# Graph attention, 16 heads: the magnitudes of heads 8 to 15 taken, stored and fetched one head ahead

### Which function is being tuned?

```python
# x: 2048 x 512, adj: 2048 x 2048 of 0 and 1, H = 16 heads of 32 columns
seq = (x @ W_seq).reshape(N, H, DH)
score1 = jnp.einsum('nhd,d->hn', seq, a1)
score2 = jnp.einsum('nhd,d->hn', seq, a2)
scores = score1[:, :, None] + score2[:, None, :]
scores = jax.nn.leaky_relu(scores, negative_slope=0.2)
scores = scores + (1.0 - adj)[None, :, :] * -65500.0
attn = jax.nn.softmax(scores, axis=-1)
hidden = jnp.einsum('hij,jhd->ihd', attn, seq).reshape(N, D_IN)
hidden = hidden @ W_out + b_out
y = jax.nn.elu(hidden)
out = _layernorm(x + y)
```

### What was edited?

The four partial maxima of heads 8 to 15 are taken in heads 1 and 2, where they were taken in heads 2 and 3. They are joined at tile 14 of head 2, where it was head 3. SyncE stores them and fetches the peaks ahead of the row of head 4, where it was ahead of the row of head 5; at that point it has waited for all masks of head 2, where it was head 3. The vector engine reduces the fetched peaks and makes the powers at tile 11 of head 4, where it was tile 7, and the scale factors at tile 13, where it was tile 10. The split of head 7's values at tile 9 thus comes ahead of both.

```diff
-MAX_AT = {(2, 9): 0, (2, 13): 1, (3, 5): 2, (3, 9): 3}
+MAX_AT = {(1, 9): 0, (1, 13): 1, (2, 9): 2, (2, 13): 3}
...
                 if h >= 2:
                     sp.wait_ge(t_ready, NT * (h - 1))
-                if h == 5:
+                if h == GRP:

                     sp.wait_ge(mx2_ready, 1)
                     sp.dma_start(scratch2.rearrange("o (h p) -> (o p) h", p=P), mx2, allow_slow_non_contiguous=True).then_inc(mx2_stored, 16)
...
-                    if h == 3 and jt == 14:
+                    if h == 2 and jt == 14:
                         dve.wait_ge(mx2_part, 4)
                         dve.tensor_reduce(mx2, mxd.rearrange("p c k -> p k c"), AX.X, ALU.max).then_inc(mx2_ready, 1)
-                    if h == 4 and jt == 7:
+                    if h == 4 and jt == 11:
                         dve.wait_ge(peaks_loaded, 16)
                         dve.tensor_reduce(mx2, peaks.rearrange("p (h q) -> p h q", q=P), AX.X, ALU.max).then_inc(peak_made, 1)
                         dve.wait_ge(peak_made, 1)
                         powers(slice(HALF, H), mx2, 1)
-                    if h == 4 and jt == 10:
+                    if h == 4 and jt == 13:
                         scale_factors(1, slice(HALF, H))
```

### What does the profiler show before the change?

The page is one execution under the profiler, slowest core; times in us unless marked ns, Lnnn a source line. Parts: engine busy times, 40 slices in busy tenths (PEclk is TensorE's granted clock), DMA queues, the critical chain, the costliest instruction groups (busy, mean ns, idle before and its releaser), DMA issues.

```text
span 521.2 us, 15251 instructions
## 1 busy us (share of the span) xinstructions
PE 503.4 (97%) x6744; PEld 456.7 (88%) x6744; DVE 459.6 (88%) x577; ACT 433.7 (83%) x462; POOL 34.8 (7%) x64
## 2 busy tenths in 40 slices
PE   7999999999999989999999999999999999899993
PEld 5788889999999889999999999999999999644542
DVE  3266899998999898999999999999998879988886
ACT  2477899798999887999999999999995989356664
POOL 3000000000000010000000000000000000035444
PEclk9899999999999989999999999999999999999998
DMA  7999995202020411201021120202202040015343
GB/s 258 395 302 344 333 332 142 86 3 82 3 83 2 115 38 55 83 3 82 3 83 31 54 83 3 83 1 83 79 7 82 3 143 3 1 62 159 122 141 122
DMA packets 31617, 53.28 MB, mean 102 GB/s; under 512 B 19392, under 2 KB 20672, under 8 KB 27584
## 3 DMA queue, kind: packets, MB, share of 16 engines
q1 hardware_dynamic: 31000, 51.79, 30.5%
q10 hardware_dynamic: 552, 0.52, 0.3%
HBM read 43.78 MB, written 4.33 MB: 92 GB/s over the span
## 4 chain that ended last, share of the span: by engine, by line
PE 80%; DVE 9%; DMA 4%; ACT 3%; issue 2%; POOL 0%; ACTq 0%; POOLq 0%; DVEq 0%
PE sums L475 35%; PE bank L489 19%; PE sums L568 10%; PE sums L400 6%; PE sums L416 4%; DVE tring L816 3%; ACT tring L614 2%; DVE tring L811 2%; DMA maxima<-Vp 2%; PE sums L387 1%; PE bank L416 1%; PE bank L556 1%; DMA Vp<-in_L_gnn_W_seq_dram 1%; DMA Vp<-maxima 1%; DVE Vp L792 1%
## 5 line engine op out<-in xcount | busy, mean ns | idle before, releaser
L614 ACT ACTIVATE tring<-abc,ab 128x2048 int8<-128x2048 f32 x150 | 292.2, 2019 | 2.0 <-PE sums L475 2.0
L475 PE MATMUL sums<-Vp,tring 128*128 128x132 f16 x4096 | 241.8, 221 | 3.5 <-issue 2.4
L475 PEld LDWEIGHTS sums<-Vp,tring 128*128 128x128 fp8e4 x4096 | 236.9, 98 | 5.5 <-issue 3.5
L816 DVE TENSOR_TENSOR tring<-adj,tring 128x1024 uint32<-128x1024 uint32 (+1 forms) x134 | 155.9, 1174 | 13.6 <-ACT tring L614 9.1
L489 PE MATMUL bank<-Vp,adj 128*128 128x132 f16 x2048 | 127.7, 222 | 2.1 <-DVE Vp L866 2.1
L489 PEld LDWEIGHTS bank<-Vp,adj 128*128 128x128 fp8e4 x2048 | 123.8, 97 | 2.3 <-DVE Vp L866 2.3
L811 DVE TENSOR_SCALAR tring<-abc,ab 128x2048 int8<-128x2048 f32 x90 | 115.5, 1283 | 0.0
L568 PE MATMUL sums<-abc,Vp 128*128 128x512 f32 (+1 forms) x136 | 57.5, 568 | 0.1
L568 PEld LDWEIGHTS sums<-abc,Vp 128*128 128x128 f32 x136 | 24.7, 190 | 22.7 <-issue 22.0
L652 ACT ACTIVATE low<-sums 128x33 f32<-128x33 f32 (+3 forms) x66 | 20.1, 393 | 24.1 <-PE sums L475 24.0
L592 ACT ACTIVATE tring<-Vp 128x2048 int8<-128x2048 f32 x16 | 30.6, 1911 | 1.2 <-DMA Vp<-in_adj_dram 1.2
(11 more groups left out here) (116 smaller groups left out, 369.7 us busy)
## 6 DMA issues: line engine op xcount, KB each, us to landing
Vp<-in_adj_dram SPq DMA_DIRECT2D x16, 1024.0 KB, 8.1
abc<-a_rows SPq DMA_DIRECT2D x15, 1024.0 KB, 4.8
abc<-in_x_dram SPq DMA_DIRECT2D x16, 256.0 KB, 7.4
Vp<-in_x_dram SPq DMA_DIRECT2D x16, 256.0 KB, 2.9
out_dram<-Vp SPq DMA_DIRECT2D x16, 256.0 KB, 2.0
abc<-in_L_gnn_W_out_dram SPq DMA_DIRECT2D x1, 1024.0 KB, 5.3
Vp<-in_L_gnn_W_seq_dram ACTq DMA_DIRECT2D x2, 256.0 KB, 5.4
Vp<-in_L_gnn_W_seq_dram SPq DMA_DIRECT2D x2, 256.0 KB, 6.1
```

The costliest lines, as they stand in the source:

```text
L475: mm = pe.matmul(bank[b][:, c * 2 * VW:(c + 1) * 2 * VW], slot(jt)[:, it * P:(it + 1) * P].bitcast(F8), Vp[:, h, jt, :, :], start=(jt == 0 ...
L614: return act.activation(slot(jt)[:, columns], row(h)[:, columns], ACT.Sign, bias=ab[:, jt, H + h:H + h + 1], scale=-1.0)
L816: return dve.tensor_tensor(words, edges, words, ALU.bitwise_and)
```

### How fast was the old version?

| what | before |
|---|---|
| median of 3 runs | 518.84 us (518.45 to 519.27) |
| the profiled execution's own time, and its span | 522.9 us, 521.2 us |
| TensorE matmul busy | 503.4 us (97%) |
| vector engine busy | 459.6 us (88%) |
| ScalarE busy | 433.7 us (83%) |
| chain that ended last: TensorE, vector engine, DMA, ScalarE | 80%, 9%, 4%, 3% |
| chain, store of the maxima (`maxima<-Vp`) | 2% |
| chain, fetch of the peaks (`Vp<-maxima`) | 1% |
| fetch of the peaks, issue to landing | 5.5 us |

### Faster or slower?

New time over old: 0.9961, so close to no change.

The changed kernel takes 517.33 us, median of 11 runs (515.87 to 518.08). The kernel before, run beside it, takes 519.27 us. The ratio is 0.9961, 95% interval 0.9946 to 0.9976: faster by 2.0 us. One of the 11 executions of the kernel before took 1828.31 us and is not in the ratio; its others lie between 518.24 and 520.60 us. The forecast was 515.0 us with a range of 513.6 to 517.2 us.

What follows compares the result with a forecast made beforehand. TensorE, busy in 97% of the span, was taken to set the time. 2.12 + (5.54 - 3.79) = 3.9 us less, 518.8 - 3.9 = 514.9 us; predicted 515.0 us, 8 in 10 between 513.6 and 517.2 us.

Steps and rivals of the forecast that it cites:

- the wait of 2.12 us of TensorE for the split of head 7's values: Head 4, ahead of the edge sums of heads 4 to 7: TensorE's wait was to go, 2.12 us less.
- 1.75 us of slow clock behind it: Head 4, the 64 products behind the wait: 5.54 us were to become 3.79 us, as the same 64 take later.
- The peaks should be there early and nobody waits for them.: Store issued one head, about 22.3 us, earlier: peaks there near 159 us; the vector engine's 2.10 us standstill in head 4 goes.
- The split of head 7's values then comes ahead of TensorE's need, by 2 us.: Head 4: the split was to end near 181 us, ahead of TensorE's need at 183 us.
- ScalarE and the vector engine follow TensorE with idle time of their own, so the 3.9 us reach the end.: Later heads: both engines have idle time, so the whole gain reaches the end, 518.8 - 3.9 = 514.9 us.
- The position behind the split is part of the gain.: Head 4: maximum, powers and factors move behind head 7's split; no separate size given, next needed for head 8, in head 5.
- The stop of 1.04 us at the end of the store is not gained; it moves along.: End of the store: the instruction stream seems to queue behind it; the 1.04 us stop moves with the store, not gained.
- The four partial maxima of 1.2 us fit into heads 1 and 2.: Moved from heads 2 and 3; in head 1 the vector engine had about 4 us of lead over TensorE and idle time.
- The row of head 4 lands in time.: Behind store and fetch, the row was to land near 162 us, some 3 us before ScalarE takes it.
- The strongest way to be slower, the store holding the instruction stream for 3.5 us more in head 3.: Head 3: some 3.5 us longer hold, another 1.75 us of slow clock, 520.2 us; slower by over 0.2% given 0.05.

### Why was the prediction wrong?

The forecast was 3.9 us less: the wait of 2.12 us of TensorE for the split of head 7's values, and 1.75 us of slow clock behind it. The direction was right; the size was not. The measured gain is 2.0 us, and the time of 517.33 us lies just above the range of 513.6 to 517.2 us. Of the 2.3 us between 515.0 and 517.33, 0.4 us is the start: the forecast counted from 518.84 us, and the kernel before had a median of 519.27 us beside the changed one. The rest is the gain that came back.

The main cause of the measured outcome: the change does take away both losses, 3.7 us of TensorE in head 4 (2.12 of waiting, 1.58 of slow clock), but about 2.0 us of it come back at once as two new waits of TensorE for the vector engine, 0.34 us for the last mask of head 4 and 1.67 us ahead of head 5 for the join of the sums of head 4. The vector engine is the limit there: from the end of one join of sums (ahead of head 4) to the end of the next (ahead of head 5) it works 24.3 us without a pause, and TensorE needs only 22.3 us for the head. The difference of 2.0 us is what TensorE waits. It is shown from two sides. With the maximum over the peaks left out, 1.04 us less vector work in head 4, the two waits fell together from 2.0 to 0.95 us, and the kernel ran at 0.9939 (0.9915 to 0.9963) of the kernel before, where the changed kernel, run again, had 0.9956 (0.9940 to 0.9972). With the same work moved to the end of head 3, where the vector engine stood idle for 1.5 us, both waits went to nothing, the one ahead of head 4 grew by 0.63 us, and the ratio was 0.9931 (0.9912 to 0.9950). These intervals overlap, so the times alone would not decide it; the two waits in the traces, which moved by the amounts expected of them, do.

Point by point:

- *The peaks should be there early and nobody waits for them.* Right. Their fetch was issued at 148.63 us and took 5.9 us, and the maximum at 180.04 us had no idle time before it.
- *The split of head 7's values then comes ahead of TensorE's need, by 2 us.* It came ahead in this kernel, but by a hair: the split ended at 177.79 us, and the round began at 178.03 us without a wait, its 64 products at full clock (3.78 us to the next group, 5.37 before). The 1.75 us of the sum set a length with the drain of the last product (5.54) against one without it (3.79); from start to start the slow clock cost 1.58 us.
- *ScalarE and the vector engine follow TensorE with idle time of their own, so the 3.9 us reach the end.* This is the step that failed. It read the vector engine's slack from the kernel before, where TensorE's own stop of 3.7 us had given that slack. Without the stop the vector engine works from 164.41 to 194.86 us without a pause, and TensorE comes to the end of head 4 sooner than the join can. The forecast moved 2.3 us of peaks work behind the split and priced it at nothing. The kernel before had the warning in it: from join to join (174.01 to 200.79 us) the vector engine took 26.78 us there, of which 2.10 were its wait for the fetch and 0.24 that for ScalarE's copy, so 24.4 us of work against TensorE's 22.3.
- *The position behind the split is part of the gain.* None that can be told, once the fetch is early. With only the early store and fetch, and the peaks read where they were before, the kernel ran at 0.9963 of the kernel before, as with both parts. TensorE waited 1.36 us for the split and only 0.40 us ahead of head 5, instead of 0 and 1.66. With only the later reading the ratio was 0.9991 (0.9968 to 1.0013), no change that can be told, although the wait for the split went there too and the vector engine did not wait for the fetch: the late store held TensorE for 1.65 us and ScalarE for 1.44 us in head 4, the vector engine stood for 1.85 us for ScalarE's mask, and TensorE lost 1.66 us ahead of head 5. So the early store and fetch gave a gain without the later reading, and the later reading gave none that can be told without them. Between the kernel with only the later reading and the changed kernel the traces place 0.7 us (5.4 and 4.7 us lost); the ratios are 1.8 us apart, with wide intervals, and the rest is not placed.
- *The stop of 1.04 us at the end of the store is not gained; it moves along.* Half right. TensorE no longer has it at that length: it lost nothing there in one execution and at most 0.46 us in the other. ScalarE, which stood for 0.80 us at the end of the store in the kernel before, now stands longer. In the changed kernel ScalarE stood until the store had landed, for 1.20 us in one execution and 2.18 us in another, and in the latter TensorE lost 1.0 us more over heads 3 to 5. With the store in 128 pieces of 32 bytes instead of 1024 of 4, which take 1.4 us instead of about 9, ScalarE's stop went, and TensorE's ahead of head 4 went with it (1.31 us to 0); counted from head 1, head 4 began 0.8 us earlier than in the one execution and 1.8 us earlier than in the other. So the store's hold is part of the cost. How much of it reaches the end stays open, since in that run the maximum over the peaks took 0.8 us longer.
- *The four partial maxima of 1.2 us fit into heads 1 and 2.* Right. No stop of TensorE appears in heads 1 and 2, and the stop ahead of head 3 went only from 0.68 to 0.93 us. The wait of 0.44 us in head 3, where two of them stood before, part of it for a mask of the vector engine, was gone in both executions of the changed kernel; the 0.46 us that one of them lost in head 3 stand for the most part at the end of the store.
- *The row of head 4 lands in time.* It does: no mask of heads 3 to 5 waits for a transfer in the changed kernel.
- *The strongest way to be slower, the store holding the instruction stream for 3.5 us more in head 3.* It did not come. The longest hold seen was 2.18 us, and on ScalarE.

The account closes. From head 1 to head 5, in the changed kernel's repeat against the kernel before: the wait for the split 2.12, the slow clock 1.58 and the stop at the end of the store with what lies about it 1.60 us less; the stops ahead of heads 3 and 4 1.42 us, the last mask of head 4 0.35 and the join ahead of head 5 1.66 us more. That is 1.9 us less, and 2.1 us to the end of the kernel; the ratio of that run says 2.3 us, and that of the first comparison 2.0 us. The execution with the shorter hold of ScalarE gained 3.2 us.

TensorE's clock, in slices of 1 us of the kernel before, behind its wait of 2.12 us (columns: stretch, length, busy time and count of each engine, then the granted clock):

```profile
186.00:187.00 1.00, 1.00 (x12) 1.00 (x10) 1.00 (x2) 1.00 (x1) 0.00 (x0) 0.50 0.00 0
187.00:188.00 1.00, 1.00 (x12) 1.00 (x10) 1.00 (x2) 1.00 (x2) 0.00 (x0) 0.50 0.00 0
188.00:189.00 1.00, 1.00 (x15) 1.00 (x13) 1.00 (x2) 1.00 (x1) 0.00 (x0) 0.67 0.06 16
189.00:190.00 1.00, 1.00 (x21) 1.00 (x19) 1.00 (x2) 1.00 (x3) 0.00 (x0) 1.00 0.00 0
```

It is 0.50 of full, that is 1.2 GHz, for about 3 us (the slice at 0.67 holds both levels), and 12 products to the microsecond instead of 21. The Trainium skill, "TensorE: Matmul & The Clock Gate", section "What's actually happening", has just these two levels, 1.2 and 2.4 GHz; the trace agrees. None of the stops in the changed kernel brought a lower clock with it: behind its 1.50 us ahead of head 5 the granted clock is 1.00. So of the 3.7 us removed the 1.58 us of slow clock stay gained; it is the waiting that comes back.

### What carries over to other kernels?

Before a wait is counted as gained, let the waiting engine arrive earlier on paper and ask who is late next. The slack of the feeding engines in the old trace contains the very stop that is to go. So take the feeding engine's time over one stage, subtract its own waits, and set the rest against the stage without the stop: here 24.4 us against 22.3. Work moved to a later place in an engine's order is only free if that engine has idle time between there and the next thing that others wait for; look for the place where it stands idle for someone else, and put the work there. And a stop called "issue" at the head of a stage is worth a look at which instruction of another engine ended just before it: here three times the vector engine's join of sums ended 0.10 to 0.11 us ahead of it.

### What did the hardware show that was not expected?

A store of 4 KB in 1024 pieces of 4 bytes took 8.4 to 9.3 us, and engines that do not use it stood still until it had landed: TensorE for 1.04 us and ScalarE for 0.80 us in the kernel before, ScalarE for 1.20 and 2.18 us in the changed kernel. That the cause is the fetch of instructions is an inference: the profile calls those stops "issue" and "remote". That the store causes ScalarE's stop is shown, since it went with the short store, 128 pieces of 32 bytes in 1.4 us. For TensorE it rests on the moment: three times it went on within 0.03 us of the landing (at 175.38 us in the kernel before, at 149.81 us in the changed one, at 179.57 us with only the later reading). The Trainium skill, "DMA: Bandwidth & Descriptors", section "Why small descriptors are slow (HBM only)", says that every packet and every DMA operation carries a fixed overhead; the two lengths agree with it.

The maximum over 128 x 1024 f32 took 1.21 us where the 128 elements of a head lay side by side, and 2.03 us where they lay 32 bytes apart. The Trainium skill, "SBUF — State Buffer", section "Door 1: The DMA port swizzle", says that each step to a new line of 16 bytes costs extra; the two times agree with it.
